# A banded-attention and LoRA block: the third norm applied behind its product, and the next input loaded and normed earlier

### Which function is being tuned?

```python
x = x + ln(attn(ln(x)))          # conv of 3 taps to q, k, v (256 each); 16 heads, causal in blocks of 128; two projections
x = x + ln(ffn(ln(x)))
# ffn, with flat = ln(x) as rows of tokens:
logits = flat @ Wr.T                              # 4 experts
gates  = softmax(top 2 of logits)
mid    = einsum('tf,erf->ter', flat, A)           # 4 experts x rank 16
delta  = sum(gates * einsum('ter,eor->teo', mid, B) * SCALE, axis=1)
```

### What was edited?

The transposes of `lora_turn` now take x1 itself from `work[t]` instead of the normed copy, so the product with the 68 columns is made of x1. `scale3` is gone. `mid_out` applies ln3 to the 68 columns: product times the token's factor, plus the column sums of `aw` times the token's shift. The column sums are made once, by eight matmuls of ones with `aw` behind the start (`aw_sum`). Two tiles' products share a bank, and `mid_out` of either waits for the second one. `SIDE` and `TAIL` are ordered anew: `lora_turn` follows the residual sum, the rest of the expert work stands some eight slots earlier, and in `TAIL` norms run over four tiles at once. The next input's `load_x` stands behind slots 43 and 46, its statistics and ln1 within the four steps that project values, `scale_x` at the end of step 0 and `turn_x` of block 0 in step 1 (before: step 2); blocks 1 to 7 follow one a step. The low parts of the four raw value chunks of batch 0 move from POOL to DVE. Left out below are semaphores, tables of names and the PE code of `aw_sum` (eight matmuls into a "turn" bank).

```diff
@@ -47,25 +47,27 @@
 
 SIDE = [
     (9, "project_out", ("side", "turn") * 2), (10, "norm2", 0, TB), (12, "add_norm2", 0, 1), (13, "add_norm2", 1, 1),
-    (14, "add_norm2", 2, 1), (15, "add_norm2", 3, 1), (16, "x1_stats", 0, 1), (17, "x1_stats", 1, 1), (18, "x1_stats", 2, 1),
-    (19, "x1_stats", 3, 1), (20, "norm3", 0, TB), (23, "scale3", 0, 2), (24, "scale3", 2, 2),
-    (26, "lora_turn", 0), (28, "lora_mid", 0), (28, "lora_turn", 1), (30, "lora_mid", 1), (30, "lora_turn", 2),
-    (32, "lora_mid", 2), (32, "lora_turn", 3), (34, "lora_mid", 3), (35, "gates", 0, TB), (38, "turn_mid", 0, TB),
-    (39, "lora_out", 0, 2), (43, "out_scale", 0, 2), (44, "lora_out", 2, 2), (44, "out_shift", 0, 2), (45, "store", 0, 2),
+    (14, "add_norm2", 2, 1), (15, "add_norm2", 3, 1), (16, "x1_stats", 0, 1), (16, "lora_turn", 0), (17, "x1_stats", 1, 1),
+    (18, "x1_stats", 2, 1), (18, "lora_mid", 0), (18, "lora_turn", 1), (19, "x1_stats", 3, 1), (20, "norm3", 0, TB),
+    (20, "lora_mid", 1), (20, "lora_turn", 2), (22, "mid_out", 0), (22, "mid_out", 1), (22, "lora_mid", 2), (22, "lora_turn", 3),
+    (24, "lora_mid", 3), (25, "mid_out", 2), (25, "mid_out", 3), (26, "gates", 0, TB), (29, "turn_mid", 0, TB),
+    (30, "lora_out", 0, 2), (34, "out_scale", 0, 2), (37, "lora_out", 2, 2), (36, "out_shift", 0, 2), (37, "store", 0, 2),
+    (40, "out_scale", 2, 2), (41, "out_shift", 2, 2), (42, "store", 2, 2),
 ]
 
 TAIL = [
-    ("project_out", ("side", "side", "stream", "stream")), ("norm2", 0, 2), ("add_norm2", 0, 2), ("x1_stats", 0, 2), ("norm3", 0, 2),
-    ("norm2", 2, 2), ("scale3", 0, 2), ("add_norm2", 2, 2), ("lora_turn", 0), ("lora_mid", 0), ("tick",), ("x1_stats", 2, 2),
-    ("norm3", 2, 2), ("lora_turn", 1), ("lora_mid", 1), ("tick",), ("scale3", 2, 2), ("gates", 0, 2), ("lora_turn", 2),
-    ("lora_mid", 2), ("tick",), ("lora_turn", 3), ("lora_mid", 3), ("tick",), ("turn_mid", 0, 2), ("gates", 2, 2),
-    ("lora_out", 0, 2, ("side", "v")), ("turn_mid", 2, 2), ("lora_out", 2, 2, ("stream", "turn")),
+    ("project_out", ("side", "side", "stream", "stream")), ("norm2", 0, TB), ("add_norm2", 0, 1), ("lora_turn", 0),
+    ("add_norm2", 1, 1), ("lora_mid", 0), ("lora_turn", 1), ("x1_stats", 0, 1), ("add_norm2", 2, 1), ("lora_mid", 1), ("lora_turn", 2),
+    ("x1_stats", 1, 1), ("add_norm2", 3, 1), ("lora_mid", 2), ("lora_turn", 3), ("x1_stats", 2, 1), ("x1_stats", 3, 1),
+    ("lora_mid", 3), ("norm3", 0, TB), ("mid_out", 0), ("mid_out", 1), ("mid_out", 2), ("mid_out", 3), ("gates", 0, TB),
+    ("turn_mid", 0, TB), ("lora_out", 0, TB, ("v", "stream", "side", "turn")),
     ("out_scale", 0, 2), ("out_shift", 0, 2), ("store", 0, 2), ("out_scale", 2, 2), ("out_shift", 2, 2), ("store", 2, 2),
 ]
 
 FILL = {HP: 2, HP + 1: 3, HP + 2: 3}
-TURN_FIRST = {3: 1, 4: 2, 5: 3, 6: 4, 7: 5, 8: 6}
-TURN_LAST = {2: 0, 8: 7}
+TURN_FIRST = {2: 1, 3: 2, 4: 3, 5: 4, 6: 5, 7: 6, 8: 7}
+TURN_LAST = {1: 0}
+LOAD_X = {43: (0, 1), 46: (2, 3)}
 
 
 def slot_order(b, turn):
...
@@ -148,7 +150,7 @@
 def low_on_dve(k):
     name = CHUNKS[k]
     if name[:2] != ("conv", 0):
-        return False
+        return name[0] == "v"
     _, b, c, j, half = name
     turn = C_ORDER.index(c)
     return turn * SLOTS + slot_order(b, turn).index((j, half)) in LOW_ON_DVE_FIRST
...
@@ -322,9 +324,9 @@
         self.put("lora_turn", b, t)
 
     def lora_mid(self, b, t):
-        self.take(("lora_mid", b, t), "side", "logits", b, t)
+        if t % 2 == 0:
+            self.take(("lora_mid", b, t), "side", "logits", b, t + 1)
         self.put("lora_mid", b, t)
-        self.later(1, lambda: self.put("mid_out", b, t))
 
     def turn_mid(self, b, t0, n):
         self.take(("turn_mid", b, t0), "turn", "mid_t", b, t0, n)
...
@@ -344,6 +346,9 @@
             self.conv(b, s // SLOTS, s % SLOTS)
             for stage, args in plan.get(s, []):
                 self.step(stage, *args)
+            if b and b + 1 < NB:
+                for t in LOAD_X.get(s, ()):
+                    self.put("load_x", b + 1, t)
 
     def step(self, stage, *args):
         steps = {
...
@@ -385,6 +390,8 @@
         done = HALF - 1
         put("lora_weights")
         put("set_up")
+        self.take(("aw_sum",), "turn", "aw_sum")
+        put("aw_sum")
         for b in range(NB):
             more = b + 1 < NB
             self.conv_chunks(b, done, ALL)
...
@@ -392,15 +399,11 @@
             for t in range(TB):
                 self.tick()
                 self.project_v(b, 0, t)
-                if b and t == 0:
-                    put("out_scale", b - 1, 2, 2)
-                    if more:
-                        put("load_x", b + 1, 0)
-                        put("load_x", b + 1, 1)
-                elif b and t == 1:
-                    put("out_shift", b - 1, 2, 2)
-                elif b and t == 2:
-                    put("store", b - 1, 2, 2)
+                if t >= 2 and more:
+                    put("x_stats", b + 1, 2 * t - 4)
+                    put("x_stats", b + 1, 2 * t - 3)
+            if more:
+                self.std("ln1", b + 1, 0, TB)
             self.settle()
             for i in range(HP + LAG):
                 head, first, last = 1 <= i <= HP, None, None
...
@@ -408,9 +411,6 @@
                     first, last, late = TURN_FIRST.get(i), TURN_LAST.get(i), TURN_LAST.get(i - 1)
                 if i >= LAG:
                     self.project_wo(b, i - LAG)
-                if more and i == 2:
-                    for t in range(TB):
-                        put("scale_x", b + 1, t)
                 if more and late is not None:
                     put("x_hi", b + 1, late)
                     put("x_lo", b + 1, late)
...
@@ -439,11 +439,6 @@
                     put("normalise", b, i - 1, 1)
                 if last is not None:
                     put("copy_x", b + 1, last)
-                if i < 2 and more:
-                    for t in (2 * i, 2 * i + 1):
-                        put("x_stats", b + 1, t)
-                if i == 1 and more:
-                    self.std("ln1", b + 1, 0, TB)
                 if i == 0:
                     self.project_v(b, 1, 0)
                 elif i == 1:
...
@@ -454,11 +449,11 @@
                     self.project_qk(b, i, 1)
                 if i == 0:
                     self.project_v(b, 1, 1)
+                if i == 0 and more:
+                    for t in range(TB):
+                        put("scale_x", b + 1, t)
                 if last is not None:
                     put("filter_x", b + 1, last)
-                if i == 0 and b and more:
-                    for t in (TB - 2, TB - 1):
-                        put("load_x", b + 1, t)
                 if more and i in FILL:
                     self.conv_chunks(b + 1, done, done + FILL[i])
                     done += FILL[i]
...
@@ -466,10 +461,7 @@
             for t in range(TB):
                 put("load_residual", b, t)
         for stage, *args in TAIL:
-            if stage == "tick":
-                self.tick()
-            else:
-                self.step(stage, NB - 1, *args)
+            self.step(stage, NB - 1, *args)
         self.settle()
 
 
...
@@ -575,7 +567,6 @@
         stats = sb("stats", [P, TB, 2, nc.vector.BN_STATS_DIM])
         varh = sb("varh", [P, TB])
         newton = sb("newton", [P, TB])
-        logits = sb("logits", [P, TB, E])
         above = sb("above", [P, TB, E, E])
         tied = sb("tied", [P, TB, E, E])
         before = sb("before", [P, TB, E, E])
...
@@ -584,7 +575,10 @@
         gexp = sb("gexp", [P, TB, E])
         gate = sb("gate", [P, TB, E])
         gsum = sb("gsum", [P, TB])
-        mid = sb("mid", [P, TB, ER])
+        lora_in = sb("lora_in", [P, TB, ER + E])
+        mid, logits = lora_in[:, :, 0:ER], lora_in[:, :, ER:ER + E]
+        aw_sum = sb("aw_sum", [P, ER + E])
+        aw_shift = sb("aw_shift", [P, TB, ER + E])
         mid2, mid_t = (tile[:, :].rearrange("p (t n) -> p t n", t=TB) for tile in (o_lo, o_hi))
         bank = [ctx.enter_context(nc.psum_tensor(f"bank{i}", [P, 512], F32)) for i in range(8)]
         score_banks, wo_banks = bank[2:4], bank[6:8]
...
@@ -887,20 +886,31 @@
                     ins.then_inc(*proj_part.now(b, t, n))
 
             def lora_turn(b, t):
-                w.wait_ge(*ln3_done(b, t))
+                w.wait_ge(*x1_done(b, t))
                 for half in range(2):
                     dst = take(("lora_turn", b, t, half))
                     for i in range(4):
                         kt = half * 4 + i
-                        ins = pe.transpose(dst[:, i * P:(i + 1) * P], y[t][:, kt * P:(kt + 1) * P], ident[:, :])
+                        ins = pe.transpose(dst[:, i * P:(i + 1) * P], work[t][:, kt * P:(kt + 1) * P], ident[:, :])
                     ins.then_inc(*x3_turned.now(b, t, half))
 
             def lora_mid(b, t):
-                acc = take(("lora_mid", b, t))
+                if t % 2 == 0:
+                    take(("lora_mid", b, t))
```

(48 more changed lines are left out.)

5 lines of the change are left out of this document (3 added, 2 removed).

### What does the profiler show before the change?

How to read it: one execution, slowest core, us unless ns; L and a number is a source line. 1 busy time by engine, 2 the same in 40 slices (tenths; PEclk the granted TensorE clock), 3 DMA queues, 4 the chain that set the end, 5 groups by cost and what they waited for, 6 DMA issues and landing times.

```text
span 891.3 us, 14541 instructions
## 1 busy us (share of the span) xinstructions
PE 767.5 (86%) x5136; PEld 674.7 (76%) x5136; DVE 588.2 (66%) x1656; ACT 390.4 (44%) x958; POOL 343.6 (39%) x316
## 2 busy tenths in 40 slices
PE   1589978898899998899899998999899999997492
PEld 1489867676789996777799996777789988875381
DVE  5999935577477276767477276777377374565947
ACT  3453454566423425556424325556324325452122
POOL 2577661566455421345335321345335420221000
PEclk9989998899999999899999999899899999999756
DMA  7259982235497578122486578121486475223002
GB/s 225 66 203 290 330 306 88 89 123 173 155 358 244 188 268 301 36 73 68 135 315 225 187 274 296 39 80 61 132 311 232 178 250 188 90 89 118 0 1 95
DMA packets 104056, 153.29 MB, mean 172 GB/s; under 512 B 7344, under 2 KB 75952, under 8 KB 103984
## 3 DMA queue, kind: packets, MB, share of 16 engines
q1 hardware_dynamic: 93744, 120.90, 40.8%
q10 hardware_dynamic: 10240, 31.46, 9.2%
HBM read 120.88 MB, written 31.46 MB: 171 GB/s over the span
## 4 chain that ended last, share of the span: by engine, by line
PE 42%; DVE 26%; ACT 8%; issue 6%; POOL 5%; DMA 3%; ACTq 0%; DVEq 0%; POOLq 0%; SPq 0%
PE bank L768 10%; PE bank L770 9%; PE bank L769 8%; PE bank L902 4%; PE bank L864 4%; PE bank L845 3%; DVE prob_t L1243 2%; DVE v L1262 2%; DVE work L1271 2%; DVE stats L1264 2%; POOL prob L1401 2%; DVE o_lo L1248 2%; PE bank L895 2%; ACT prob L1018 2%; DVE filt L1146 2%
## 5 line engine op out<-in xcount | busy, mean ns | idle before, releaser
L768 PE MATMUL bank<-f_hi,w_pair 128*128 128x256 f32 x768 | 223.7, 291 | 15.2 <-DVE f_lo L1150 7.2
L769 PE MATMUL bank<-f_lo,w_pair 128*128 128x256 f32 x768 | 218.9, 285 | 0.0
L770 PE MATMUL bank<-f_hi,w_pair 128*128 128x256 f32 x768 | 218.5, 285 | 0.0
L1390 POOL TENSOR_TENSOR w_pair<-raw,w_pair 128x512 fp32r<-128x512 f32 (+1 forms) x111 | 151.3, 1374 | 128.4 <-ACT w_pair L968 128.1
L768 PEld LDWEIGHTS bank<-f_hi,w_pair 128*128 128x128 f32 x768 | 149.0, 194 | 20.8 <-DVE f_lo L1150 8.6
L1401 POOL TENSOR_TENSOR prob<-prob,rtotal 128x512 f32<-128x512 f32 x64 | 82.4, 1298 | 210.0 <-DVE rtotal L1235 210.0
L769 PEld LDWEIGHTS bank<-f_lo,w_pair 128*128 128x128 f32 x768 | 148.8, 194 | 0.5
L770 PEld LDWEIGHTS bank<-f_hi,w_pair 128*128 128x128 f32 x768 | 148.7, 194 | 0.0
L1018 ACT ACTIVATE prob<-prob,ntop 128x128 f32<-128x128 f32 x256 | 99.3, 391 | 51.7 <-DVE ntop L1231 51.2
L968 ACT ACTIVATE w_pair<-raw 128x512 fp32r<-128x512 f32 (+1 forms) x120 | 71.0, 611 | 65.7 <-PE bank L770 47.8
L1397 POOL TENSOR_TENSOR k_t<-q_t 128x256 f32<-128x256 f32 x48 | 42.1, 897 | 82.3 <-ACT q_t L985 78.6
(11 more groups left out here) (128 smaller groups left out, 1492.7 us busy)
## 6 DMA issues: line engine op xcount, KB each, us to landing
w_pair<-kept_pairs SPq DMA_DIRECT2D x120, 512.0 KB, 4.6
raw<-conv_w SPq DMA_DIRECT2D x96, 256.0 KB, 4.1
kept_pairs<-w_pair ACTq DMA_DIRECT2D x40, 512.0 KB, 3.9
work<-x SPq DMA_DIRECT2D x32, 512.0 KB, 6.5
out<-work ACTq DMA_DIRECT2D x16, 512.0 KB, 5.0
w_pair<-kept_pairs SPq DMA_DIRECT2D x24, 256.0 KB, 3.1
v<-conv_w SPq DMA_DIRECT2D x12, 256.0 KB, 4.8
kept_pairs<-w_pair ACTq DMA_DIRECT2D x8, 256.0 KB, 2.9
```

What stands on the lines that cost most here:

```text
L768: pe.matmul(dst, w_h, m_h, start=start, stop=False)
L769: pe.matmul(dst, w_h, m_l, start=False, stop=False)
L770: return pe.matmul(dst, w_l, m_h, start=False, stop=stop)
L1390: pool.tensor_tensor(lo, raw_of(k)[:, 0:n], hi.bitcast(F32), ALU.subtract).then_inc(*split_low_pool.now(k))
```

### How long did it take before?

| what | value |
|---|---|
| median of 3 runs | 891.31 us (888.69 to 894.07) |
| the profiled execution | 893.23 us |
| its span, first to last instruction | 891.3 us |
| PE busy | 767.5 us (86%) |
| DVE, ACT, POOL busy | 588.2, 390.4, 343.6 us |
| mean granted clock of PE | 0.941 of full speed |
| moved by transfers | 153.29 MB |

### What did the forecast say?

PE, busy for 86% of the span, was taken to bound the kernel through its waits and the lowered clock behind them. -6.5 + 6.2 - 16.2 - 8.0 + 1.5 = -23.0: 893.2 becomes 870.2, 868 on the median's scale; range 854 to 881.

### What happened to the run time?

New time over old: 0.9776, so faster.

The changed kernel took 870.17 us in the median (869.66 to 871.77), the kernel before 890.53 beside it: a ratio of 0.9776 (95% interval 0.9756 to 0.9797). Forecast was 868.0, with a range of 854 to 881. The profiled execution took 870.3 us, its span 868.5 against 891.3: 22.8 us went, where the prediction's sum had 23.0. The sum is nearly right, but several of its terms are not: the heads, the tail and the hand-overs came out 4.8 us worse than forecast, the convolutions, the start and the transfers 4.6 us better. That these cancel is luck.

What follows compares the result with a forecast made beforehand.

Steps and rivals of the forecast that it cites:

- Hand-over: Steps 8 and 9, batches 0 to 2: block 7 transposed early ends PE's 3.55 us waits; 16.2 us gained, bounds 10 and 18.
- Convolution: Batches 1 to 3: transposes need only x1, so waits for ln3 and in `lora_mid` go; 6.5 us gained, bounds 4 and 7.
- Head: Steps 0 to 3, batches 0 to 2: new waits, one more block and a slower clock; 6.2 us lost.
- The clock comes on top ... I take 3 us a batch: Head: three gaps of 2.3 to 3.2 us lower PE's clock; 3 us a batch lost, bounds 0 and 6.
- the first rival: Head costs nothing more, as its gaps overlap the low clock; 9 us less, 859; chance 0.18.
- the loads are issued 10 us before they are needed: Next input's loads, around the head: the argument against the rival in which loads or weights land late.
- the three signs named against the forecast: Clock of 1.0 in the tail; PE waiting for w_pair near the convolution's end; DVE waiting for work<-x.
- Transfers: Input loads and stores come sooner onto the convolution's weights in saturated transfers; 0 to 3 us a batch, 1.5 lost in all.
- The rival with new waits: Loads or weights land late; 5 us in batches 1 and 2, 878; chance 0.18.
- Tail: After the last projection: four tiles at once, 5.28 us each at clock 0.50, ending at 883.3; 8.0 us gained.
- The rival with full clock: Tail at full clock, 2.65 us a tile, end at 874; 10 us less, 858; chance 0.07.
- Start: Before the main work: ones matmuls cost 0.5 us, value low parts on DVE gain 0.5; they cancel.

Runs made afterwards that it cites:

- the run with the old order: Changed kernel with the transposed blocks' order put back (block 0 in step 2, block 7 last in step 8), loads and statistics still early: 873.23 us, ratio 0.9807.
- the run with the norm's part alone: Changed kernel with the next input's loads, statistics, scaling and block order put back, only the third norm's changes kept: 876.44 us, ratio 0.9836.

### Why was the prediction right, and where it was not?

**Hand-over** (-16.2, measured -15.6, and 16.3 by the run with the old order): right in place, cause and size. Three waits of 3.55 us became 0.35.

**Convolution** (-6.5, measured -8.7): right in place, and the run with the norm's part alone keeps it all. All three convolutions gained, batch 2's 3.7 us most; the upper bound of 7 was too low by 1.7. The named cause explains only half: PE's waits in the three convolutions fell from 5.0 to 2.2 us, and batch 2's clock, now 1.00 throughout, gives back the 1.6 forecast. Some 4 us more are spread over short pieces of PE's work, and their cause is not shown. A wait of 0.54 a batch for the gates is left ahead of the transposes for the second product; it was not foreseen.

**Head** (+6.2, measured +8.8). The size is near in part by luck. Up to the first scores batch 2 lost 6.7 us where 2.3 were forecast, and behind them 0.2 where 1.7 were; batch 1 likewise lost 5.6 and won back 0.4, and batch 0 gained 3.2 and not 1.3. Behind the scores the extra block costs most of what the waits gone from steps 1 and 3 give back. The waits named were there: ahead of the first scores (2.3 forecast; 3.1 came), in step 2 (3.2; 2.27), ahead of the last value tile (2.9; 0.54, since slow scores had used the time up). Two steps failed. "The clock comes on top ... I take 3 us a batch" is wrong: with the clock at 0.92 in place of 0.78 the head is as long, because PE runs into the copy of block 0, which hangs on scores, masks and exponentials and not on PE's pace. The lower bound of that price, 0, was the right one, and the first rival had the reason ("chains on DVE and ACT, which a slow PE hardly lengthens"). What filled the gap is the second failed step: "the loads are issued 10 us before they are needed". That of tile 2 was issued 2.5 us before DVE was ready for it (523.82, and 530.04 less the 3.67 waited is 526.4), that of tile 3 at 526.54, so DVE waited 3.3 and 3.7 us in batches 1 and 2, ahead of the key copy. This was one of the three signs named against the forecast; the clock of the tail was not, and PE's waits for w_pair came behind the convolution, among the values. The wait ahead of the scores is this landing, and not the queue of statistics from which it was forecast: without DVE's 3.67 us the key copy would have ended at 532.6, before PE was ready for the scores at 533.3 (an estimate from the rows). Only in batch 0, where DVE does not wait for the input, is it that queue, with 1.6 us.

**Transfers** (+1.5): mis-sized. PE waited 4.2 us for weights, most of it in the heads of batches 1 and 2, and so within their +8.8. Issuing the input sooner moved nothing, since the transfers are saturated over this stretch; the rows before already had 1.02 there. The rival with new waits had the mechanism and nearly the price: up to the first scores batch 2 lost 4.4 us more than forecast, against its 5.

**Tail** (-8.0, measured -6.4): the tiles cost 5.24 us each as forecast (5.28), and the first x1 came 5.8 us behind the projection (5.5 forecast). What was missed is that the eight products ran at half the clock for 5 us of the 6 they took. The forecast stood on the clock staying at 0.50, and in the profiled execution it did; of the six other profiled runs with the same tile work behind the same idle time, it came back in four (tails of 47.7 to 50.1 us) and not in two (53.5 and 53.8), so this too was partly luck. The rival with full clock (which the prediction calls the last) would have been right about the price: it gave 10 us less, and the run that kept PE busy through the idle time measured 10.3 less than the changed kernel.

**Start** (0, measured -1.3): not clear of the spread, since runs with the changed kernel's start took 119.6 to 122.0 us up to there; the value weights' low parts have no part in it that can be measured.

### What carries over to other kernels?

Look behind a wait before paying to remove it or to raise the clock in it: the same added matmuls gained nothing where the next wait hung on DVE and ACT, and 10 us in three heads where only waits of 0.8 us or less stood behind it. Where PE idles for some microseconds ahead of narrow work at the end of a kernel, matmuls that nobody reads can be worth more than the tail's restructuring (here 10 us against 6). A load issued sooner gained nothing where the transfers were already busy all the time. Compare runs stage by stage and not by their whole times alone: the same tail work took 47.7 us in one profiled execution and 53.8 in another, with the clock.

### What was not expected of the hardware?

The tail's transposes and products of 68 columns kept the full clock where they met it, and did not reliably win it back. Entered at 1.0 they ran at 1.0 for 12.8 us. Entered at 0.50, after PE had idled 5.8 us, they stayed there to their end in three profiled executions (21.1 us in the changed kernel, with PE busy throughout); in four others the clock came back 8.1, 8.5, 12.3 and 12.3 us into them. When it fell varied as well: 2.4 us into PE's idle time in the kernel before, 2.7 in the run with 12 added matmuls, 3.6 to 4.6 in the seven. The Trainium skill (TensorE: Matmul & The Clock Gate, Part 1: The HAM clock gate) says that sustained activity brings the full clock back. The four executions and the 18 wide matmuls agree, the 21.1 us do not. Why the same tile work brings the clock back in one execution and not in another stays open. The spread of the times fits it (862.9 to 870.2 with 12 matmuls, 859.5 to 861.5 with 24), but one execution of each was profiled.
